# Mixture of experts with rows turned two groups or tiles ahead, the down product two tiles behind, and more slots

### What does this kernel compute?

```python
def _L0_ffn_ref(x, router_w, expert_bias, w1, w3, w2, sw1, sw3, sw2):
    xf = x.reshape(-1, d)
    for i in range(sw1.shape[0]):
        shared = shared + _ffn(xf, sw1[i], sw2[i], sw3[i])   # silu(x w1) * (x w3), then w2
    logits = xf @ router_w.T + expert_bias
    rw, sel = jax.lax.top_k(logits, TOPK)                    # TOPK = 2 of E = 8
    rw = softmax(rw)
    combine = einsum('tk,tke->te', rw, one_hot(sel, E))
    ...                                                      # out += combine[:, e] * _ffn(xf, expert e)
    return (out + shared).reshape(bs, sl, -1)
```

### What does the change do?

In routing, rows wait in five slots and transposed rows in three; group 1 and group 2 are transposed and group 2 normalised before the gate of group 0. In the experts, rows have six slots, weights and results five; a tile is transposed two tiles ahead and its down product comes two tiles behind its up products.

```diff
@@ route_and_share
-    slots = 3
+    slots, xT_slots = 5, 3
...
-            set_ids(0)
-            set_ids(1)
+            for g in range(slots - 1):
+                set_ids(g)
...
-                if g + 2 < NG:
-                    set_ids(g + 2)
+                if g + slots - 1 < NG:
+                    set_ids(g + slots - 1)
...
             copy_xT(0)
             normalise(1)
             double(1)
+            copy_xT(1)
+            normalise(2)
+            double(2)
             for g in range(NG):
                 open_gate(g, 0)
                 open_gate(g, 1)
-                if g + 1 < NG:
-                    copy_xT(g + 1)
+                if g + 2 < NG:
+                    copy_xT(g + 2)
                 open_gate(g, 2)
                 open_gate(g, 3)
-                if g + 2 < NG:
-                    normalise(g + 2)
-                    double(g + 2)
+                if g + 3 < NG:
+                    normalise(g + 3)
+                    double(g + 3)
...
                 up(g, 0)
                 up(g, 1)
-                if g >= 1:
+                if g == 0:
+                    turn_x(1)
+                else:
                     down(g - 1)
-                if g + 1 < NG:
-                    turn_x(g + 1)
+                if g + 2 < NG:
+                    turn_x(g + 2)
                 place(g)
@@ run_experts
-    x_slots, w_slots, y_slots = 4, 3, 3
+    x_slots, w_slots, y_slots, depth = 6, 5, 5, 3
...
-        xT = sb("e_xT", [128, 2, GT])
+        xT = sb("e_xT", [128, depth, GT])
-        h = sb("e_h", [128, 2, halves, GT])
+        h = sb("e_h", [128, depth, halves, GT])
...
             copy_xT(0)
+            copy_xT(1)
             for t in range(TILES):
-                if t + 1 < TILES:
-                    copy_xT(t + 1)
+                if t + 2 < TILES:
+                    copy_xT(t + 2)
...
                 hidden(t, 0)
-                if t >= 1:
-                    weigh(t - 1)
+                if t >= 2:
+                    weigh(t - 2)
                 hidden(t, 1)
+            weigh(TILES - 2)
             weigh(TILES - 1)
...
             turn_x(0)
+            turn_x(1)
             for t in range(TILES):
-                if t + 1 < TILES:
-                    turn_x(t + 1)
+                if t + 2 < TILES:
+                    turn_x(t + 2)
                 up(t, 0)
-                if t >= 1:
-                    down(t - 1)
+                if t >= 2:
+                    down(t - 2)
                 up(t, 1)
+            down(TILES - 2)
             down(TILES - 1)
```

More of the change, by code:

```diff
@@ L958, in route_and_share @@
         xs = sb("m_xs", [128, slots, top_k, GB, ROW])
-        xT = sb("m_xT", [128, 2, GT])
+        xT = sb("m_xT", [128, xT_slots, GT])
         logits = sb("m_logits", [128, GB, routed])
@@ L1085, in copy_xT @@
                 act.wait_ge(x_turned.sem, x_turned.at(g, 1))
-                if g >= 2:
-                    act.wait_ge(up_ready.sem, up_ready.at(g - 2, shared_units))
-                nc.scalar.activation(xT[:, g % 2, :], turn_ps[:, :], ACT.Copy).then_inc(xT_ready.sem, 1)
+                if g >= xT_slots:
+                    act.wait_ge(up_ready.sem, up_ready.at(g - xT_slots, shared_units))
+                nc.scalar.activation(xT[:, g % xT_slots, :], turn_ps[:, :], ACT.Copy).then_inc(xT_ready.sem, 1)
             def open_gate(g, n):
@@ L1281, in router @@
                 for j in range(GB):
-                    last = nc.tensor.matmul(r_ps[:, j, :], xT[:, g % 2, j * 128:(j + 1) * 128],
+                    last = nc.tensor.matmul(r_ps[:, j, :], xT[:, g % xT_slots, j * 128:(j + 1) * 128],
                                             core.w["m_router"][:, :], start=True, stop=True)
@@ L1304, in up @@
                     pe.wait_ge(h_ready.sem, h_ready.at(g - 1, shared_units + n - 1))
-                nc.tensor.matmul(g_ps[:, n % 2, :], core.w["m_w1"][:, n, :], xT[:, g % 2, :], start=True, stop=True)
-                nc.tensor.matmul(u_ps[:, n % 2, :], core.w["m_w3"][:, n, :], xT[:, g % 2, :],
+                nc.tensor.matmul(g_ps[:, n % 2, :], core.w["m_w1"][:, n, :], xT[:, g % xT_slots, :], start=True, stop=True)
+                nc.tensor.matmul(u_ps[:, n % 2, :], core.w["m_w3"][:, n, :], xT[:, g % xT_slots, :],
                                  start=True, stop=True).then_inc(up_ready.sem, 1)
@@ L1432, in copy_xT @@
                 act.wait_ge(x_turned.sem, x_turned.at(t, 1))
-                if t >= 2:
-                    act.wait_ge(up_ready.sem, up_ready.at(t - 2, halves))
-                nc.scalar.activation(xT[:, t % 2, :], turn_ps[:, :], ACT.Copy).then_inc(xT_ready.sem, 1)
+                if t >= depth:
+                    act.wait_ge(up_ready.sem, up_ready.at(t - depth, halves))
+                nc.scalar.activation(xT[:, t % depth, :], turn_ps[:, :], ACT.Copy).then_inc(xT_ready.sem, 1)
             def open_gate(t, n):
@@ L1459, in hidden @@
                 dve.wait_ge(silu_ready.sem, silu_ready.at(t, n + 1))
-                if t >= 2:
-                    dve.wait_ge(downed.sem, downed.at(t - 2, 1))
-                nc.vector.tensor_tensor(h[:, t % 2, n, :], silu[:, n, :], u_ps[:, n, :],
+                if t >= depth:
+                    dve.wait_ge(downed.sem, downed.at(t - depth, 1))
+                nc.vector.tensor_tensor(h[:, t % depth, n, :], silu[:, n, :], u_ps[:, n, :],
                                         ALU.mult).then_inc(h_ready.sem, 1)
@@ L1495, in up @@
                     pe.wait_ge(h_ready.sem, h_ready.at(t - 1, n + 1))
-                nc.tensor.matmul(g_ps[:, n, :], w[:, t % w_slots, n, :], xT[:, t % 2, :], start=True, stop=True)
-                nc.tensor.matmul(u_ps[:, n, :], w[:, t % w_slots, halves + n, :], xT[:, t % 2, :],
+                nc.tensor.matmul(g_ps[:, n, :], w[:, t % w_slots, n, :], xT[:, t % depth, :], start=True, stop=True)
+                nc.tensor.matmul(u_ps[:, n, :], w[:, t % w_slots, halves + n, :], xT[:, t % depth, :],
                                  start=True, stop=True).then_inc(up_ready.sem, 1)
@@ L1506, in down @@
                         last = nc.tensor.matmul(o_ps[:, t % 2, j * D:(j + 1) * D],
-                                                h[:, t % 2, n, j * 128:(j + 1) * 128],
+                                                h[:, t % depth, n, j * 128:(j + 1) * 128],
                                                 w[:, t % w_slots, 2 * halves + n, :],
```

### Where does the old version spend its time?

The page is one execution under the profiler, slowest core; times in us unless marked ns, Lnnn a source line. Parts: engine busy times, 40 slices in busy tenths (PEclk is TensorE's granted clock), DMA queues, the critical chain, the costliest instruction groups (busy, mean ns, idle before and its releaser), DMA issues. The chain is left out here.

```text
span 3407.9 us, 53312 instructions
## 1 busy us (share of the span) xinstructions
PE 2742.9 (80%) x16584; PEld 1619.2 (48%) x16584; DVE 2479.9 (73%) x3903; ACT 1721.0 (50%) x3206; POOL 1929.8 (57%) x1747
## 2 busy tenths in 40 slices
PE   7868788799799177888887887669999999997555
PEld 5545555466566023333333333236666666665222
DVE  6878888566344369999999999956666666664777
ACT  7756666543122165555565565434444444442665
POOL 5457777477466467677677777623333333332444
PEclk9989999899899689898898899999999999997555
DMA  6710000011355343333333333300000000000000
GB/s 214 328 22 17 17 18 16 7 42 43 113 161 141 99 162 125 136 133 115 149 124 124 137 136 124 124 4 5 3 5 5 3 5 3 5 3 1 10 18 22
DMA packets 130100, 248.97 MB, mean 73 GB/s; under 512 B 41057, under 2 KB 97910, under 8 KB 109314
## 3 DMA queue, kind: packets, MB, share of 16 engines
q1 hardware_dynamic: 119250, 228.98, 19.7%
q0 software_dynamic: 9088, 16.94, 1.4%
q10 hardware_dynamic: 1584, 0.79, 0.1%
HBM read 189.34 MB, written 59.13 MB: 73 GB/s over the span
## 5 line engine op out<-in xcount | busy, mean ns | idle before, releaser
L1803 POOL TENSOR_TENSOR s_drive<-s_du,s_b_sb 128x1024 f32<-128x1024 f32 x256 | 602.5, 2357 | 260.7 <-DVE s_state_ps L2029 260.5
L2142 PE MATMUL s_y_ps<-s_read,w_ident 128*128 128x512 f32 x1024 | 543.1, 664 | 185.5 <-DVE s_read L2043 185.4
L2029 DVE TENSOR_TENSOR_SCAN s_state_ps<-s_decay_ps,s_drive 128x512 f32<-128x512 f32 x512 | 600.3, 1218 | 97.1 <-ACT s_decay_ps L1936 63.2
L1936 ACT ACTIVATE s_decay_ps<-s_delta,neg_rate 128x508 f32<-128x508 f32 x512 | 348.0, 686 | 365.3 <-DVE s_state_ps L2029 365.1
L2142 PEld LDWEIGHTS s_y_ps<-s_read,w_ident 128*128 128x128 f32 x1024 | 200.5, 209 | 513.7 <-DVE s_read L2043 290.1
L2043 DVE TENSOR_TENSOR s_read<-s_state_ps,s_c_sb 128x1024 f32<-128x1024 f32 x256 | 313.4, 1224 | 12.7 <-DVE s_state_ps L2029 1.4
L2365 ACT ACTIVATE c_pT<-c_turn_ps 77x512 f32<-77x512 f32 x256 | 148.9, 586 | 248.6 <-PE c_turn_ps L2566 248.5
L2299 POOL TENSOR_TENSOR x<-c_xs,w_c_bo 128x128 f32<-128x128 f32 x64 | 31.1, 486 | 427.0 <-DVE c_xs L2405 427.0
L747 ACT ACTIVATE b_pT<-b_turn_ps 77x512 f32<-77x512 f32 x256 | 145.3, 591 | 117.9 <-PE b_turn_ps L872 117.9
L1422 POOL DMA_INDIRECT m_y_scratch<-e_y,e_index x156 | 152.7, 979 | 91.9 <-DVE e_y L1468 50.2
L681 POOL TENSOR_TENSOR b_p<-b_p,b_top 128x1232 f32<-128x1232 f32 x64 | 144.0, 2250 | 92.5 <-DVE b_top L804 92.5
(11 more groups left out here) (367 smaller groups left out, 6493.7 us busy)
## 6 DMA issues: line engine op xcount, KB each, us to landing
s_b_sb<-s_bc_scratch SPq DMA_DIRECT2D x64, 1024.0 KB, 4.6
s_c_sb<-s_bc_scratch SPq DMA_DIRECT2D x64, 1024.0 KB, 4.7
m_rows_scratch<-fill SPq DMA_DIRECT2D x33, 1040.0 KB, 27.1
e_w<-in_m_we_dram SPq DMA_DIRECT2D x39, 384.0 KB, 3.2
e_xg<-m_rows_scratch SPq DMA_DIRECT2D x39, 260.0 KB, 3.4
k_y<-m_y_scratch SPq DMA_DIRECT2D x32, 256.0 KB, 3.7
out_dram<-q_result SPq DMA_DIRECT2D x16, 256.0 KB, 2.3
x<-in_x_dram SPq DMA_DIRECT2D x13, 256.0 KB, 2.8
```

The source lines that it names most:

```text
L1803: nc.gpsimd.tensor_tensor(drive[:, n % 2, :, :], du[:, s, :, :], b_sb[:, n, :].unsqueeze(1).broadcast_to([128, halves, GT]), ALU.mult).the ...
L1936: nc.scalar.activation(decay[:, m, :, 1:], delta[:, s, m, :].rearrange("p (b t) -> p b t", t=T)[:, :, 1:], ACT.Exp, scale=core.neg_rate[:, ...
L2029: nc.vector.tensor_tensor_scan(state[:, h, :], decay[:, h, :, :].rearrange("p b t -> p (b t)"), drive[:, n % 2, h, :], 0.0, ALU.mult, ALU. ...
L2142: last = nc.tensor.matmul(y_ps[:, m, :], core.ident[:, :], read[:, n % deep, m, :], start=False, stop=(n == states - 1))
```

### How long did it take before?

| | before |
|---|---|
| median of 3 runs | 3405.95 us (3398.32 to 3414.68) |
| the profiled execution's own time | 3409.67 us |
| its span in the profile | 3407.9 us |
| PE / DVE / ACT / POOL busy | 80% / 73% / 50% / 57% |
| mean granted TensorE clock | 0.903 |
| routing, from its first row to its last scatter | 653 to 874 us of the span |
| expert tiles, from first load to last scatter | 883 to 1118 us of the span |

### Faster or slower?

Slower: a run takes 0.65% more time than it did.

| | before | after |
|---|---|---|
| median, same set of runs | 3407.8 us (3398.3 to 3416.0, 10 runs) | 3431.5 us (3417.4 to 3438.2, 10 runs) |
| ratio after to before | | 1.0065, 95% interval 1.0046 to 1.0085 |
| span of the profiled execution | 3407.9 us | 3435.1 us |
| mean granted TensorE clock in it | 0.903 | 0.900 |

A forecast was written before the change was run, and what follows sets the result against it. It took TensorE to bound the expert tiles and GpSimd routing, so only edges cost: 6.3 + 2 + 5.1 = 13.4 us over 3405.95, giving 3419.5 us, between 3408 and 3428.

The forecast's parts named there:

- start of routing: Routing's start: ScalarE's first Silu, behind copy, normalising, doubling and table load, starts 6.3 us later; choice, scatters and GpSimd follow.
- end of the experts: Experts' end: down product two tiles behind leaves GpSimd one more tile, four scatters of 0.98 + 0.3 each, 5.1 us unhidden.
- three edges: Start of routing 6.3, start of the experts 2 and end of the experts 5.1 us: 13.4 us in sum.
- No gain in the middle: Steady state of routing and expert tiles: no gain expected, as GpSimd sets routing's pace and TensorE is full in the tiles.
- strongest way to the other side: Routing groups: slots remove buffer pressure behind the 1.3 us gap from power to first scatter; 16 gaps, less 13.4, about 3398 us.
- Start of the experts: Experts' start: TensorE must turn tile 2 before the first up product, estimated 2 us more waiting for the next load.

### Why was the prediction wrong in its time?

The change made the kernel 0.65% slower (0.46 to 0.85%), 22 us on 3408. The main cause is that it lengthens the edges of two stages whose middles it cannot shorten: the start of routing by 9.0 us and the end of the experts by 5.0, of 18.9 us that the changed phase grew by. The forecast had this mechanism, with 13.4 us for three edges, 3419.5 us (its terms add up to 3419.4) and a range to 3428. The measured median was 3431.5. One term of the sum was too small, the start of routing, and the gaps between the stages were not in it.

**No gain in the middle.** The forecast took TensorE as full in the expert tiles and GpSimd as the pace of routing. Routing took 201.5 us from first to last scatter before and 201.3 after; with more slots and nothing else it stayed at 201.3, and the whole kernel at +2 us (-4 to +8). The strongest way to the other side was a gap of 1.3 us on GpSimd in each group, which it put down to full buffers. The gap is 1.34 us before, after, and with more slots alone. It lies between GpSimd's power and its first scatter, while VectorE makes the rows' weights from that power, so slots cannot remove it.

**Start of routing: forecast 6.3 us, measured 9.0 (18.4 to 27.4). This is the step that failed by size.** The forecast moved the first Silu behind the copy, the normalising, the doubling (a second copy of the rows) and the table load, and let VectorE's choice, the first scatter and all of GpSimd's stream follow by that amount. The Silu came 6.9 us later (9.5 to 16.4 behind the start of routing). 6.3 of that is the order; the rest is that TensorE's clock had risen 0.6 us later, so that group 1 was transposed later. In the kernel with the routing alone changed it had not, and the Silu came 6.3 us later (15.8). The choice followed by 6.9 us, but the first scatter did not: TensorE had stood 4.8 us instead of 1.4 before it placed group 0 (counted the rows before each row), was then granted half its clock, and took 0.4 us more for the placing and 3.5 instead of 1.8 us for the next gate and up products, with VectorE's weights and the scatters waiting behind. That is 2.1 us more, which the forecast put at nothing. With ScalarE's first gates put ahead of the copy and the normalising alone, the start fell to 20.4 us; with the placing also ahead of the second turning (transposing) it was 19.2. In three executions with this start unrepaired it was 26.4, 27.4 and 28.0 us, so the 9.0 is good to about 1 us.

The load of the table itself took 1.28 us; before, it was hidden in ScalarE's wait. The Trainium skill, page "ScalarE: Activation LUTs", section "What ACT_TABLE_LOAD costs", gives about 1283 ns for the load, and the trace agrees. The Trainium skill, page "TensorE: Matmul & The Clock Gate", Part 1, says that the array's clock falls to the lower of its two levels when it is idle; the granted clock of 0.50 behind the wait agrees.

**Start of the experts: forecast 2 us, measured 2.3.** The first up product stood 8.4 us behind the first load, against 6.1. The stage up to its last down product is only 1.4 us longer. TensorE ran the first tile at 1.2 GHz for longer, 1.3 us, which also happened with more slots alone (1.1 us). Against that, the wait of 1.41 us for the last tile's hidden values is gone, and 0.4 us of turning now lie ahead of the first up product. The forecast had none of these three.

**End of the experts: forecast 5.1 us, measured 5.0.** The last scatter stood 6.1 us behind the last down product before and 11.1 after. With the down product put back to one tile behind it was 6.1 again. GpSimd needs 5.15 us for a tile's four scatters and has a period of 5.66 us, so of what TensorE holds back in the middle it can catch up only 0.5 us a tile, and nothing at the end.

**Not in the sum: 2.5 us of gaps.** From routing's last scatter to the experts' first load it took 11.2 to 11.4 instead of 9.9 us, in every kernel with five slots in routing and in none with three; from the experts' last scatter to the combination's first load 9.8 or 9.9 instead of 8.8, in every kernel with the larger expert slots. Each slot brings semaphores that are raised at the start of the stage and waited for and cleared at its end. Which of these takes the time was not tried.

**What the change did not do.** The combination was 1.2 us longer, but it took between 37.0 and 38.6 us over the eight kernels, 38.1 in the one with the routing alone changed and 37.0 in one with all of the experts' change, so I put this down to chance. The start of the scan was 3.1 us longer (42.3 against 39.2 from its first normalising to its first drive product). The scan's code is unchanged. In the profiled execution of the changed kernel its first products ran at a granted clock of 0.52, against 0.66 before. Over eight kernels this stretch took between 39.2 and 42.4 us, and 39.3 in one that had nearly the whole change (down product put back), so I put it down to where the clock happened to stand, not to the change; no run tested that. The Trainium skill, page "TensorE: Matmul & The Clock Gate", Part 1, calls the number of slow matmuls at a start variable from run to run; the spread of these eight traces agrees.

In the order of the phase, the stages give 9.0 (start of routing) - 0.2 (its middle) + 1.4 (gap) + 1.4 (experts to the last down product) + 5.0 (their end) + 1.1 (gap) + 1.2 (combination) = 18.9 us; the ratio gives 22 us (16 to 29). Against the forecast that is 5.5 us more, and 3405.95 + 18.9 would be 3424.9, still inside its range. What carried the median over 3428 is the rest: the ten runs of the kernel before had a median 1.8 us above the three that the forecast started from, and the two medians differ by 4.8 us more than the stages. In the two traces everything beyond the stages lies in code that did not change, and 18.9 is within the ratio's interval, so I take this part for bad luck and not for a step of the forecast.

The one test of all edges together: with the gates first, the placing ahead of the second turning and the down product one behind, and all slots and the two-ahead turning kept, 15 us of the 22 came back by the ratio (1.0020, 1.0003 to 1.0036) and 11.1 us of the 18.9 by the stages. What stays in the stages, 7.8 us, is 3.4 in the experts up to their last down product, 2.6 in the two gaps, 1.3 in the combination and 0.8 at the start of routing, less 0.3 in its middle.

What stays open: how the total splits between the halves. By stage lengths routing costs 10.5 us and the experts 6.7. By whole times routing alone cost 17 us (8 to 25) and the experts alone 1 (-4 to +7). The intervals allow both. Phases with the same code differed by up to 10 us between profiled executions (the second cross attention took 834.3 us in the one with the experts alone, 844.3 and 844.4 in the two kernels compared), so a total of this kernel can't settle some microseconds, and the stage lengths can.

### What carries over to other kernels?

Before a pipeline is made deeper, look in the steady state for idle time on the engine that bounds the stage; if it has none, each added stage of depth is paid at both ends, in fill and in the queue of whatever drains it (here one tile of scatters, 5 us). Where the bounding engine does wait, find what it waits for before slots are added: here GpSimd's gap was the way of its own result through VectorE and back. An in-order engine's prologue is part of the critical path: an instruction for group 2 that is put ahead of group 0's first gate holds back everything behind that gate (7 us), although it is needed much later. A delay that leaves TensorE standing can also cost a slow restart behind it (2.1 us here). Compare stages by first and last starts in the traces when the effect is near the spread of the totals.

### What did the runs show of the hardware?

- TensorE waited 4.77 us with 0.32 us of work in 5 us, and its granted clock was then 0.50; the next gate and up products, 4 x 512 columns, took 3.5 us instead of 1.8. A wait of 2.26 us in the kernel with the gates first had no such result: the first two of the same products took 1.10 us, against 2.06.
- From the experts' first up product to the next turning TensorE took between 4.4 and 5.9 us over the eight kernels for the same eight matmuls, as the granted clock rose sooner or later; 4.4, 5.0 and 5.5 us in the three with the old order.
- The clock at the start of the scan, from the windows of the kernel before and of the changed one, with the same instructions in both:

```profile
1174.00:1184.00 10.00, 7.34 (x15) 3.54 (x16) 1.40 (x11) 4.72 (x12) 1.26 (x1) 0.66 0.00 0
```

```profile
1198.00:1208.00 10.00, 7.50 (x12) 3.41 (x13) 1.24 (x11) 3.89 (x10) 1.27 (x1) 0.52 0.00 0
```

- Two more row slots in routing lengthened the gap between two stages by 1.3 to 1.5 us, larger expert slots the next one by 1.0 or 1.1 us, each in all of the six kernels that had them.
